# A sandwich layer on one core: bias constants in fewer instructions, casts and LayerNorms on other engines, side uses placed by a new rule

## What was changed

Bias constants: `triA` and `triB` become one tile `tri`, so that each step writes both halves with one instruction for each of two partition ranges; the step that multiplies by UNSCALE is dropped, since it works on scaled ends, and those ends are computed ahead of the first LayerNorm's apply. The high parts of the projection weights are cast by ScalarE after half of its indicator copies, and the other half moves behind. GpSimd holds its `Q1` clearing until the first LayerNorm is applied. The copy of the router weights moves ahead on ScalarE. The LayerNorms of batch rows 1 to 3 are applied by GpSimd. `paced` takes new costs and follows when banks are filled and read; the carry between groups 0 and 1 is 18 maxima in place of 14.

```diff
-COST = dict(max=7, qk=14, v=7, rows=4, ..., ln1=7, ln1_stats=25, ln1_apply=14,
-            ln_y=25, ln_x1=25, ln_xf=27)
+COST = dict(max=6.3, qk=13, v=7, rows=3, ..., ln1=6.3, ln1_stats=28,
+            ln_y=28, ln_x1=28, ln_xf=30)
+COPIED = dict(qk=13, ln1=7, xT=13, aT=7, y=7)
...
+GROUP = 770
 def paced(items, total=None):
     places, end = place_times()
     total = total or cost_of(items)
-    out, cost, k, owed = [], 0.0, 0, 0
-    for use, after in zip(items, items[1:] + [("",)]):
-        while k < len(places) - 1 and places[k][0] < cost / total * end:
+    out, cost, k, vector, read, turn = [], 0.0, 0, 0.0, [], []
+    scale = GROUP / end
+    for j, use in enumerate(items):
+        kind, hook = use[0], use[0] in HOOKS
+        while k < len(places) - 1 and places[k][0] * scale < max(cost / total * GROUP, 0 if hook or len(read) < SIDE else
+                                                                 read[-SIDE] + 1):
             k += 1
+        at = places[k][0] * scale
         out.append((places[k][1], *use))
-        cost += COST[use[0]] + owed
-        owed = 0
-        if use[0] in LATER and after[0] == "max":
-            owed = COST[use[0]] - BEHIND
-            cost -= owed
+        cost += COST[kind]
+        turn.append((at, kind, None if hook else len(read)))
+        if not hook:
+            read.append(at)
+        if kind in LATER and j + 1 < len(items) and items[j + 1][0] == "max":
+            cost -= COST[kind] - BEHIND
+            continue
+        if len(turn) == 2:
+            turn.reverse()
+            cost += COST[turn[1][1]] - BEHIND
+        for begun, what, i in turn:
+            filled = begun + (6 if i is not None else 0) + COPIED.get(what, 0)
+            if what in ("aT", "y"):
+                read[i] = filled
+            else:
+                vector = max(vector, filled) + COST[what]
+                if i is not None:
+                    read[i] = vector
+        turn = []
     return out
...
-CARRY_EVEN, CARRY_ODD = 20, 14
+CARRY_EVEN, CARRY_ODD, CARRY_1 = 20, 14, 18
...
-    return [(k, [("ln1_stats", b)]), (k + 4, [("ln1_apply", b)]), (k + 7, [("ln1", b, 0)]), (k + 9, [("ln1", b, 1)])]
+    return [(k, [("ln1_stats", b)]), (k + 8, [("ln1", b, 0)]), (k + 10, [("ln1", b, 1)])]
...
         @block.gpsimd
+            pool.wait_ge(s_ln1, 1)
             for hg in range(HG):
                 for odd in range(2):
                     c.then(pl.memset(heads(Q1w, part(odd)[2], hg, odd), 0.0))
...
-            for k in range(1, B):
-                power(k)
+            for b in range(1, B):
+                power(b)
+                pool.wait_ge(s_hi1, NH * b)
+                pl.tensor_tensor(xn[:], xs[:], mv[:, :, 0, None].broadcast_to([P, T, D]), ALU.subtract).then_inc(s_centred, 1)
+                pool.wait_ge(s_centred, b)
+                pl.tensor_tensor(xn[:], xn[:], rstd[:, :, None].broadcast_to([P, T, D]), ALU.mult).then_inc(s_ln1, 1)
...
         @block.scalar
+            indicators(0)
+            act.wait_ge(s_wqk, 32)
+            copy(wqk_hi[:], wqk_st).then_inc(s_wqkh, 1)
+            copy(wv_hi[:], wv_st).then_inc(s_wqkh, 1)
...
             def late_constants():
+                indicators(1)
                 max_windows(1)
...
                 if use == maxima(0, 0)[0]:
+                    act.wait_ge(s_rwT, 1)
+                    copy(rwT[:], psO[:, 0:E]).then_inc(s_rwTc, 1)
                     max_windows(0)
...
-            act.wait_ge(s_rwT, 1)
-            copy(rwT[:], psO[:, 0:E]).then_inc(s_rwTc, 1)
             group(0, AT_0, SIDE_0, (1, 0, 1), None, first=True)
...
         @block.vector
             ln1_stats(0)
+            cl, cr = convb[:, :, 0], convb[:, :, NDIST - 1]
+            ... (cl8, cr8, cm8 scaled by UNSCALE)
+            c.then(v.tensor_tensor(dcon[:], cl8[:], cr8[:], ALU.subtract))
+            dve.sem_inc(s_t, 1)
             ln1_apply(0)
-            c.mark(v.tensor_copy(wqk_hi[:], wqk_st))
-            c.mark(v.tensor_copy(wv_hi[:], wv_st))
+            dve.wait_ge(s_wqkh, 2)
...
             def constants():
-                each = [(j, rb, k) for j, rb in rows for k in range(2)]
-                for j, rb, k in each:
-                    c.mark(v.tensor_tensor(tval[rb, k], (triA, triB)[k][rb, j, None, :].broadcast_to([32, H, TB]),
-                                           dcon[rb, :, None].broadcast_to([32, H, TB]), ALU.mult))
+                for j, rb in rows:
+                    c.mark(v.tensor_tensor(tval[rb], tri[rb, j, :, None, :].broadcast_to([32, 2, H, TB]),
+                                           dcon[rb, None, :, None].broadcast_to([32, 2, H, TB]), ALU.mult))
                 c.wait()
...
-                for j, rb, k in each:
-                    c.mark(v.tensor_scalar(tval[rb, k], tval[rb, k], UNSCALE, None, ALU.mult))
-                c.wait()
-                for j, rb, k in each:
-                    c.mark(v.tensor_copy(thi[rb, k], tval[rb, k]))
+                for j, rb in rows:
+                    c.mark(v.tensor_copy(thi[rb], tval[rb]))
                 c.wait()
```

More of the change, by code:

```diff
@@ L62 @@
 PLACES = 3
-COST = dict(max=7, qk=14, v=7, rows=4, mxp=3, otr=8, aT=1, y=1, xT=7, lg=50, pos=45, ln1=7, ln1_stats=25, ln1_apply=14,
-            ln_y=25, ln_x1=25, ln_xf=27)
-HOOKS = ("mxp", "ln1_stats", "ln1_apply", "ln_y", "ln_x1", "ln_xf")
+COST = dict(max=6.3, qk=13, v=7, rows=3, mxp=3, otr=7, aT=1, y=1, xT=6.3, lg=34, pos=37, ln1=6.3, ln1_stats=28,
+            ln_y=28, ln_x1=28, ln_xf=30)
+COPIED = dict(qk=13, ln1=7, xT=13, aT=7, y=7)
+HOOKS = ("mxp", "ln1_stats", "ln_y", "ln_x1", "ln_xf")
 def at_unit(u, p=0):
@@ L159, in ln1_at @@
 def ln1_at(b, k):
-    return [(k, [("ln1_stats", b)]), (k + 4, [("ln1_apply", b)]), (k + 7, [("ln1", b, 0)]), (k + 9, [("ln1", b, 1)])]
+    return [(k, [("ln1_stats", b)]), (k + 8, [("ln1", b, 0)]), (k + 10, [("ln1", b, 1)])]
 def group_0():
-    own, first, second = maxima(1, 1), maxima(0, 0), maxima(0, 1)[:N_HALF - CARRY_ODD]
+    own, first, second = maxima(1, 1), maxima(0, 0), maxima(0, 1)[:N_HALF - CARRY_1]
     early = {8 * (k + 1): [use] for k, use in enumerate(QK[1][:3])}
@@ L180 @@
 SIDE_0 = paced(group_0())
-SIDE_1 = paced(side_list(CARRY_ODD, N_HALF - CARRY_EVEN, {5: [OTR[0]], 6: [OTR[1]]}))
+SIDE_1 = paced(side_list(CARRY_1, N_HALF - CARRY_EVEN, {5: [OTR[0]], 6: [OTR[1]]}))
 SIDE_EVEN, SIDE_ODD = paced(LIST_EVEN), paced(LIST_ODD)
@@ L365, in sandwich_kernel @@
         ones16 = sb("ones16", [P, P], F16)
-        triA = sb("triA", [P, 2, TB])
-        triB = sb("triB", [P, 2, TB])
+        tri = sb("tri", [P, 2, 2, TB])
         selhi = sb("selhi", [P, 2])
@@ L471, in sandwich_kernel @@
         s_ind = sem("indicators_spread")
+        s_wqkh = sem("projections_hi_ready")
         s_dve = sem("vector_setup_chain")
@@ L493, in sandwich_kernel @@
         s_ln1 = sem("ln1_ready")
+        s_centred = sem("x_centred")
         s_hi1 = sem("xT_hi_ready")
@@ L730, in _ @@
             c.mark(pl.memset(mhalf[:], -0.5))
-            for m, val in ((ind, 0.0), (ident, 0.0), (triA, 1.0), (triB, 1.0), (selhi, 1.0), (sello, 1.0)):
+            for m, val in ((ind, 0.0), (ident, 0.0), (tri, 1.0), (selhi, 1.0), (sello, 1.0)):
                 c.mark(pl.memset(m[:], val))
@@ L754, in _ @@
             for k, first in enumerate((0, DQK)):
-                pick(triA[:, k, :], ALU.is_gt, first, col, -1, 0.0)
-                pick(triB[:, k, :], ALU.is_gt, first + TB, col, -1, 0.0)
+                pick(tri[:, k, 0, :], ALU.is_gt, first, col, -1, 0.0)
+                pick(tri[:, k, 1, :], ALU.is_gt, first + TB, col, -1, 0.0)
                 pick(selhi[:, k:k + 1], ALU.is_ge, -first, [[0, 1]], 1, 0.0)
@@ L997, in _, with indicators @@
             act.wait_ge(s_cst, N_CST_IND)
-            for hg in range(HG):
+            def indicators(hg):
                 for odd in range(2):
@@ L1341, in _ @@
                     pe.wait_ge(s_split, 1)
+                if use[0] == "v":
+                    pe.wait_ge(s_split, 2)
                 if NH <= i < 2 * NH:
@@ L1525, in ln1_stats @@
                 ch = Chain(dve, s_ln, b * 2 * T)
+                if b:
+                    dve.wait_ge(s_ln1, b)
                 dve.wait_ge(s_xs, 16 * (b + 1))
@@ L1546, in _ @@
             ln1_stats(0)
-            ln1_apply(0)
-            dve.wait_ge(s_wqk, 32)
-            c.mark(v.tensor_copy(wqk_hi[:], wqk_st))
-            c.mark(v.tensor_copy(wv_hi[:], wv_st))
-            c.wait()
-            c.mark(v.tensor_tensor(wv_lo[:], wv_st, wv_hi[:], ALU.subtract))
-            c.wait()
+            cl, cr = convb[:, :, 0], convb[:, :, NDIST - 1]
+            dve.wait_ge(s_wcb, 16)
+            c.mark(v.tensor_scalar(cl8[:], cl, UNSCALE, None, ALU.mult))
+            c.mark(v.tensor_scalar(cr8[:], cr, UNSCALE, None, ALU.mult))
@@ L1555, in _ @@
+            c.mark(v.tensor_scalar(cm8[0:BLK], cl[0:BLK], UNSCALE, None, ALU.mult))
+            c.mark(v.tensor_scalar(cm8[BLK:P], cr[BLK:P], UNSCALE, None, ALU.mult))
```

(25 more changed lines are left out.)

## What the kernel has to compute

```python
def attn(x, W_qk, W_v, W_out, b_out, conv):
    q, k = split(x @ W_qk); v = x @ W_v            # 8 heads
    dist = clip(seq[None, :] - seq[:, None], -10, 10) + 10
    a = softmax(q @ k.T * 64 ** -0.5 + conv[:, dist])
    return (a @ v) @ W_out + b_out
x = x + layernorm(attn(layernorm(x)))
x = x + layernorm(ffn(layernorm(x)))               # shared expert + top 2 of 8 routed experts
```

## The kernel as it stood

| | before |
|---|---|
| median of 3 runs | 970.28 us |
| profiled execution: time / span | 970.51 us / 968.8 us |
| TensorE matmul busy | 850.1 us (88%) |
| VectorE busy | 733.9 us (76%) |
| ScalarE busy | 550.2 us (57%) |
| GpSimd busy | 260.8 us (27%) |
| chain that ended last | PE 58%, DVE 24%, issue 8%, DMA 3%, ACT 3%, POOL 2% |

### One profiled run, no edit

The page is one execution under the profiler, slowest core; times in us unless marked ns, Lnnn a source line. Parts: engine busy times, 40 slices in busy tenths (PEclk is TensorE's granted clock), DMA queues, the critical chain, the costliest instruction groups (busy, mean ns, idle before and its releaser), DMA issues.

```text
span 968.8 us, 17611 instructions
## 1 busy us (share of the span) xinstructions
PE 850.1 (88%) x6273; PEld 417.0 (43%) x6273; DVE 733.9 (76%) x1702; ACT 550.2 (57%) x800; POOL 260.8 (27%) x266
## 2 busy tenths in 40 slices
PE   3569879999999999899899999999979599998873
PEld 1123334344434434433443443443545377764433
DVE  8988987787797778589677769870498458875994
ACT  6835445755555654564555555456745357776651
POOL 8210101001321051150206123006023304443773
PEclk9789999999999999999999999999999799999997
DMA  6320630020030021003003002000200124303411
GB/s 177 69 109 1 176 111 23 1 66 2 1 88 1 2 64 48 2 1 88 3 1 96 1 1 66 24 1 16 66 1 5 38 86 125 122 30 94 117 34 33
DMA packets 52746, 48.18 MB, mean 50 GB/s; under 512 B 5577, under 2 KB 41296, under 8 KB 52666
## 3 DMA queue, kind: packets, MB, share of 16 engines
q1 hardware_dynamic: 49338, 42.39, 16.0%
q0 software_dynamic: 3328, 4.73, 1.5%
HBM read 20.72 MB, written 16.02 MB: 38 GB/s over the span
## 4 chain that ended last, share of the span: by engine, by line
PE 58%; DVE 24%; issue 8%; DMA 3%; ACT 3%; POOL 2%; SPq 1%; DVEq 0%; ACTq 0%; POOLq 0%
PE psX L1290 10%; PE psX L1242 10%; PE psS L1316 8%; PE psS L1317 8%; DVE mxh L1634 4%; DVE KL L1625 3%; DVE probs L1785 2%; PE psS L1365 2%; DVE bst L1499 2%; DVE Q L1625 2%; PE psS L1367 2%; PE psS L1366 2%; PE psS L1319 2%; DVE V L1794 2%; PE psX L1365 1%
## 5 line engine op out<-in xcount | busy, mean ns | idle before, releaser
L1634 DVE TENSOR_REDUCE mxh<-psX 128x1 f32<-128x512 f32 x496 | 322.8, 686 | 94.8 <-PE psX L1245 60.7
L991 ACT ACTIVATE probs<-psS 128x1024 f32<-128x1024 f32 x256 | 260.5, 1024 | 218.2 <-PE psS L1319 155.0
L1242 PE MATMUL psX<-K,Q 128*128 128x512 f16 x496 | 182.5, 384 | 23.4 <-DVE mxh L1634 6.8
L1316 PE MATMUL psS<-Q,K 128*128 128x512 f16 x512 | 194.3, 380 | 4.0 <-issue 2.3
L1317 PE MATMUL psS<-Q,K 128*128 128x512 f16 x512 | 193.9, 379 | 0.0
L1290 PE MATMUL psX<-probs,V 128*32 128x512 f32 x1024 | 136.4, 605 | 0.1
L1242 PEld LDWEIGHTS psX<-K,Q 128*128 128x128 f16 x496 | 46.5, 97 | 131.8 <-issue 63.4
L742 POOL TENSOR_TENSOR rstd<-vare,mhalf 128x8 f32<-128x8 f32 (+1 forms) x24 | 34.8, 1452 | 215.2 <-DVE vare L1511 199.4
L1319 PEld LDWEIGHTS psS<-devS,both_of 128*128 128x128 f16 x576 | 56.0, 97 | 68.3
L1794 DVE SCALAR_TENSOR_TENSOR V<-V,psS 128x512 f32<-128x512 f32 x64 | 43.5, 684 | 53.2 <-ACT V L1067 40.6
L1316 PEld LDWEIGHTS psS<-Q,K 128*128 128x128 f16 x512 | 50.2, 98 | 70.7 <-ACT probs L991 15.8
(11 more groups left out here) (237 smaller groups left out, 1607.2 us busy)
## 6 DMA issues: line engine op xcount, KB each, us to landing
xs<-in_L_attn_x_dram SPq DMA_DIRECT2D x8, 512.0 KB, 4.6
Q<-Q SPq DMA_DIRECT2D x16, 256.0 KB
K<-K SPq DMA_DIRECT2D x16, 256.0 KB
K<-KL SPq DMA_DIRECT2D x16, 256.0 KB
y_dram<-xfw SPq DMA_DIRECT2D x8, 512.0 KB, 6.1
xg_dram<-xfw SPq DMA_DIRECT2D x5, 528.0 KB, 5.5
K<-xg_dram SPq DMA_DIRECT2D x8, 330.0 KB, 3.0
Q<-in_L_ffn_rg_dram SPq DMA_DIRECT2D x8, 256.0 KB, 2.7
```

What stands on the lines that cost most here:

```text
L991: nc.scalar.activation(probs[:, u % 8, :], psS[u % 2][:], ACT.Exp, scale=SCALE).then_inc(s_exp, 1)
L1242: last = mm(dst, Q1[:, hd, qt * P:(qt + 1) * P], K1[:, hd, h * HALF:(h + 1) * HALF], start=True, stop=not pieces)
L1316: mm(o, K1[:, hd, kt], Q1[:, hd, cols], start=True, stop=False)
L1634: v.tensor_reduce(mxh[:, a, g * TH + qt % TH, h:h + 1], src, AX_X, ALU.max).then_inc(free, 1)
```

## Measured

Four executions of the changed kernel took 948.19 to 949.62 us, median 948.79 us; four of the kernel before had a median of 970.45 us.

The account below looks back on a forecast made before the run. VectorE was taken to bound the first stage, TensorE from group 0 to 660 us. Savings of 6 + 1.3 + 2 + 1.5, about 10.8 us, gave 959.5 us, range 953.5 to 966.

Parts of the forecast that it names:

- the first stage: From the start, where VectorE bounds: shorter bias constants, held Q1 clearing and casts off VectorE together save 6 us.
- the earlier copy of the router weights: Start of group 0: TensorE's 1.7 us wait for rwT goes, counted as 1.3 us.
- the LayerNorms moved to GpSimd: In the groups: three applies of 2.13 us leave VectorE; group 0 has TensorE idle over 10 us; counted 2 us.
- the new placing: In the groups: aims at waits for banks read by the splits; gains and new stalls together counted as 1.5 us.
- the 6.2 us for the splits of Q: In the groups: TensorE's waits for banks read by Q's splits, the one size named for the placing's target.
- new stalls: Placing crowds uses towards ends of groups; with GpSimd's longer LayerNorm, eight groups lose 1.5 us each, ending at 972 us.
- The bias constants with the scaled ends: First stage, VectorE, 17.91 to 27.34 us: dropped UNSCALE multiplication, moved small operations and double-width steps save 3.2 us.
- The apply of the first LayerNorm: First stage, VectorE: 4.21 us beside GpSimd's Q1 clearing, 2.13 us with GpSimd quiet; holding the clearing gives about 2 us.
- The casts: First stage: they leave VectorE, worth about 1 us of the path because the transposes still have to follow.
- The feared price: Before the transposes: TensorE stands for GpSimd's longer LayerNorm; with crowded group ends, 12 us given back, ending at 972 us.

## Review

### Why the prediction missed by half

The forecast was 959.5 us, as a sum of four terms: the first stage 6, the earlier copy of the router weights 1.3, the LayerNorms moved to GpSimd 2, the new placing 1.5, together 10.8 us. Measured were 21.7 us. The direction held, and so did the first term in its sum. The last term was far too small: the new placing is the main cause of the measured outcome, worth 12 to 14 us.

The new placing was priced at 1.5 us. It sets where the side work (row maxima, the next group's Q and K, values, token work) stands among the attention scores in TensorE's list. With the old placing and its costs put back into the changed kernel the time was 962.45 us, 13.7 us more; with the new placing alone in the kernel before it was 958.93 us, 11.7 us less than that kernel's 970.63 us. So the placing is worth 12 to 14 us, more than half of the whole. Within it the part that acts is the term that keeps a use from standing before its PSUM bank is reckoned to be read (the bank term): without that term, and with the new durations kept, the kernel took 962.00 us; with the term and the old durations it took 952.18 us. The mechanism is in TensorE's waits in the eight attention groups. TensorE runs its list in order, so a row maximum or a piece of token work that stands too early, in a bank that VectorE still reads for the split of a Q or K, holds up the scores behind it. These waits were 17.4 us before and 7.3 us after the change, 5.5 us with the new placing alone, 19.6 us with the old placing and 23.0 us without the bank term. In group 2 the first half fell from 46.1 to 42.0 us, while the second half, which took over some of the maxima, rose from 37.0 to 39.5.

Where the forecast went wrong on this: it named one line of those waits, the 6.2 us for the splits of Q, and counted 1.5 us net. The same view had 6.1 and 5.1 us for the splits of K, released by the same instruction and open to the same rule. And it set new stalls against the gain, with no row that gave their size; where it feared them, at the ends of groups, they hardly came in group 2. Of the 2.5 us by which its second half grew, 2.1 us are matmul work that moved there; TensorE's idle time rose by 0.4 us, against 2.0 us less in the first half.

The first stage was priced at 6 us, and in its sum that was about right: VectorE begins its row maxima 6.6 us earlier (32.87 against 39.44 us). With the first stage and the earlier router copy alone changed, priced at 7.3 us together, the kernel took 965.22 us, 5.4 us less than before. That the first stage's sum held is partly luck, since its parts missed both ways. The bias constants with the scaled ends that they start from took 9.4 us of VectorE's path and now take 5.2 us (15.60 to 20.77 us), so 4.3 us and not 3.2. The apply of the first LayerNorm fell from 4.21 to 2.44 us, but before the change the next instruction had begun beside its end (at 12.90 us), so VectorE's path gained only 1.0 us where 2 were counted (9.50 to 12.90 us before, 9.57 to 11.93 after). The casts had taken 2.3 us of the path (12.90 to 15.24 us); as VectorE now waits 1.05 us for ScalarE's copy of the transposed x, 1.3 us of that is gained, where 1 was counted. The trace has the apply's operations at 1,057 ns at most beside GpSimd's clearing of Q1 and at 339 ns in the median; in the changed kernel one operation still took 839 ns, beside smaller clearings by GpSimd. "SBUF — State Buffer" of the Trainium skill, in the section "Who interferes with whom", says that a `tensor_scalar` can enter a mode in which VectorE and GpSimd exclude each other for the whole instruction; the longest operations agree with that. No run undid the holding by itself.

The router copy was priced at 1.3 us, from a wait of 1.7 us at the first scores. The wait went, but the time did not stay. With the first stage and this copy alone changed, the first Exp of the attention came 8.15 us earlier and the end of group 1 only 6.2 us: TensorE reached its maxima while VectorE was still splitting the next group's K, and waited there, 0.34 and 0.97 us. Behind the wait that was removed stood VectorE, which was only 6.6 us ahead.

The LayerNorms were priced at 2 us. With them on VectorE again, and all else as changed, the kernel took 952.91 us, 4.1 us more. The two profiled executions differ by 2.7 us, of which 2.0 us are in group 0, where the LayerNorms run; no single wait explains the rest. The feared price was real but small: TensorE stood 3.1 us in all before the three transposes, for GpSimd's result.

The three pieces tried separately add up to nearly the whole: 5.4 for the first stage with the router copy, 11.7 for the placing in the kernel before, 4.1 for the LayerNorms, 21.2 of 21.7 us. With the 13.7 us that the placing is worth in the changed kernel the sum is 23.2 us, so the close fit is partly chance. The carry of 18 maxima (four more that group 0 leaves to group 1) was not varied by itself; between the profiles group 0 became shorter and group 1 longer, as the move of four maxima would have it.

### What to carry to other kernels

When an engine runs a fixed order, add up all waits that one cause releases, over all consumers, before pricing a reordering; one line of the list is not the cause's size. In such an order a use that is issued before its buffer is free costs every instruction behind it, so place by when the buffer is read, and check durations second. Removing a wait buys only the lead of the next engine in line, so look up when that one is ready.

### What the runs showed of the hardware

The attention groups 3 to 6 are two passes of a loop, and at the jump back, between groups 4 and 5, TensorE waits for nothing that the profile shows. Of the eight kernels profiled, the four whose placing lacks the bank term had a gap of 2.24 to 2.28 us there; the four with it, 3.4 to 4.0 us. The timelines of the kernel before and of the changed one:

```profile
468.25 0.39 PE L1316 MATMUL psS<-Q,K 128*128 128x512 f16 x1 [2.28 <-issue]
```

```profile
451.50 0.61 PE L1348 MATMUL psS<-Q,K 128*128 128x512 f16 x1 [3.38 <-issue]
```

After the longer gap the same matmul takes 0.61 us in place of 0.39. The granted clock (third column from the end) of the next microseconds, of the changed kernel:

```profile
452.00:455.00 3.00, 3.00 (x14) 1.74 (x13) 0.69 (x1) 0.80 (x1) 0.00 (x0) 0.50 0.00 0
455.00:458.00 3.00, 3.00 (x17) 1.36 (x19) 1.41 (x3) 1.83 (x5) 0.53 (x1) 0.72 0.00 0
```

of the kernel before:

```profile
469.00:472.00 3.00, 3.00 (x26) 1.74 (x24) 1.41 (x3) 2.22 (x4) 0.30 (x1) 1.00 0.01 3
```

and of the kernel with only the first stage changed, whose gap was 2.24 us and whose first matmul behind it still took 0.39 us:

```profile
463.00:466.00 3.00, 3.00 (x15) 1.79 (x12) 1.11 (x2) 1.77 (x3) 0.00 (x0) 0.55 0.01 3
```

At 0.50 TensorE runs at 1.2 GHz and does 14 instructions in 3 us where it does 26 at 2.4 GHz. Of the four kernels with the short gap, two stayed at 1.00 and two fell, to 0.53 and 0.55. The half group with the jump was longer than the same half group of the other pass by 2.2 to 2.3 us in the two kernels whose clock stayed at 1.00, by 3.8 us in two that fell after the short gap, and by 6.4 to 7.0 us in the four with the long gap. So in these profiles the new placing gives some 2.5 to 5 us back at this one jump. The section "Instruction fetch mechanics" of the page "Runtime: NRT & Kernel Launch" of the Trainium skill says that a taken jump out of the fetched range makes the engine wait for the fetch of its target. The place of the gap agrees, and in the 10 us around it the only DMA packets are four on the instruction queues, before and after the change alike; why it is longer with the new placing was not tried, and each kernel was profiled once.
